# Taking a graph attention layer's scores from the unnormalised rows, with the normalisation applied to the scores

## The chip, the cores and the metric

The kernel runs on one core of one Trainium2 chip. The metric is the time of the whole program on the device in microseconds (us), the median of several executions. Lower is better.

## The reference, cut to what matters

The input x has 4096 rows of 128 numbers, adj is a 4096 x 4096 matrix of zeros and ones. Four residual layers follow each other: a first attention layer, 30 rounds of a small feed-forward layer, a second attention layer and a mixture of 16 experts. The second attention layer is the one that the change touches:

```python
def _layernorm(x, axis=-1, eps=1e-05):
    m = jnp.mean(x, axis=axis, keepdims=True)
    v = jnp.var(x, axis=axis, keepdims=True)
    return (x - m) / jnp.sqrt(v + eps)

def _L1_gnn_ref(h, adj, a):
    wh1 = h @ a[:f]
    wh2 = h @ a[f:]
    e = jax.nn.leaky_relu(wh1 + wh2.T, negative_slope=0.2)
    e = jnp.where(adj > 0, e, -9e15)
    attention = jax.nn.softmax(e, axis=1)
    return attention @ h
...
x = x + _L1_gnn_ref(_layernorm(x, axis=-1), adj, L1_gnn_a)
x = x + _L1_ffn_ref(_layernorm(x, axis=-1)[None], ...)[0]
```

So with h the normalised rows, every row needs two scores, h times each half of a. A row of adj without any one gets the plain mean of all rows of h.

## The kernel before, in words

The 4096 rows lie in SBUF as X, 32 blocks of 128 rows by 128 numbers (NB = 32 blocks, NG = 8 groups of GB = 4 blocks). Each engine has an instruction stream of its own, written out in program order; semaphores are the only coupling. Every stage is one block of code, and a new block starts on all engines together.

The stages around the change are three blocks of code.

The first (lines 948 to 1092) may be called the score stage. VectorE (DVE) measures the rows (L1054, L1057), computes y = 1/sqrt(variance + eps) of all rows (L1059 and the helper `emit_rsqrt`, L100 to L107) and writes the normalised rows H = (X - mean) * y, one block at a time (L1062). After every fourth block it raises `h_ready`. TensorE (PE) turns the four blocks of H (L999), ScalarE (ACT) copies the turned blocks to SBUF (L1036), and PE multiplies them with the two halves of a (L1005, a result of 2 columns per block). VectorE takes the scores `ab` (L1067) and reduces them (L1070 to L1072), PE spreads the two maxima over the partitions (L1011), VectorE makes the arguments of the exponentials (L1074 to L1081), ACT applies them (L1039, L1041), and PE spreads the factor alpha over the partitions (L1026), which ACT copies out (L1048). Between L1011 and L1026 PE sums all 32 blocks of H with a matrix of ones (L1015); VectorE takes that sum as `total`, the mean of h (L1090).

The second (lines 1100 to 1196) holds a slow path for scores that lie far apart, behind a branch on the value `far`.

The third (from line 1244 on) holds the attention itself and then the experts. The attention runs in 4 super steps of 32 steps. In step j ACT turns a slice of the stored mask into bf16 (L1369), VectorE multiplies it with the factors (L1731, 128 x 1024), and PE multiplies the scaled rows hB of block j with it in two matrix products of 512 columns, four records in the trace (L1503). VectorE may run 3 steps ahead of PE (the buffer `pairs` has 3 slots), ACT 3 steps ahead of VectorE. In super step 0 VectorE also makes the scaled rows: before steps 0, 4, 8 and so on it multiplies 4 blocks of H with the factor `near` (`scaled`, L1603, L1606). hB and H are the same memory. The later super steps also finish the rows of the super step before, and route them to experts.

PSUM has 8 banks; super step 0 accumulates in banks 0 and 1, super step 1 in banks 2 and 3, and bank 3 held the sum of L1015 before.

Of the kernel before, what the change touches and what calls it, by code (L numbers as in the profile page):

```python
# [16 lines left out]
ALU = mybir.AluOpType  # L17
# [92 lines left out]
def network(nc, x, adj_t, wq, wk, wv, a0, ln_w, ln_b, wf, bf, a1, gate_w, gate_b, w1, w2, w3, out):  # L110
    with ExitStack() as ctx:
        def sb(name, shape, dt):
            return ctx.enter_context(nc.sbuf_tensor(name, shape, dt))
# [821 lines left out]
        aw = sb("aw", [P, 2], F32)  # L935
        ab = sb("ab", [P, 2, NB], F32)
# [10 lines left out]
        near, gamma = FF[:, 0, :], FF[:, 1, :]  # L947
        with ExitStack() as c3:
# [6 lines left out]
            h_ready = sem3("g_h_ready")  # L955
            hT_psum = sem3("g_hT_psum")
            hT_ready = sem3("g_hT_ready")
# [32 lines left out]
            def _(pe):  # L990
                pe.wait_ge(aw_in, 16)
                for u in range(NG + 1):
                    if u < NG:
                        pe.wait_ge(h_ready, u + 1)
                        if u >= 2:

                            pe.wait_ge(hT_ready, u - 1)
                        for b in range(GB):
                            last = pe.transpose(ps[:, u % 2, b * P:(b + 1) * P], H[:, u * GB + b, :], ident[:, :])  # L999
                        last.then_inc(hT_psum, 1)  # L1000
                    if u >= 1:
                        pe.wait_ge(hT_ready, u)
                        for b in range(GB):
                            k = (u - 1) * GB + b
                            last = pe.matmul(ps[:, 2, 2 * k:2 * k + 2], hT[:, (u - 1) % 2, b * P:(b + 1) * P],  # L1005
                                             aw[:, :], start=True, stop=True)
                        last.then_inc(ab_psum, 1)

                pe.wait_ge(b_max, 2)
# [4 lines left out]
                for b in range(NB):  # L1014
                    last = pe.matmul(ps[:, 3, 0:D], ones[:, :], H[:, b, :], start=(b == 0), stop=(b == NB - 1))  # L1015
                last.then_inc(th_psum, 1)
# [14 lines left out]
            def _(act):  # L1031
                for u in range(NG):
                    act.wait_ge(hT_psum, u + 1)
                    if u >= 2:
                        act.wait_ge(ab_psum, u - 1)
                    act.activation(hT[:, u % 2, :], ps[:, u % 2, :], ACT.Copy).then_inc(hT_ready, 1)  # L1036
# [14 lines left out]
            def _(dve):  # L1051
# [48 lines left out]
        with ExitStack() as c5:  # L1100
# [22 lines left out]
            def _(act):  # L1123
                with act.If(is_far(act) > 0):
                    with act.Fori(0, NG) as g:
                        for b in range(GB):
                            r = g * GB + b

                            act.wait_ge(far_done, r + 1)
# [9 lines left out]
            def _(pe):  # L1139
                with pe.If(is_far(pe) > 0):  # L1140
                    with pe.Fori(0, NB) as r:
                        pe.wait_ge(far_done, r + 1)
# [21 lines left out]
            def _(dve):  # L1164
                with dve.If(is_far(dve) > 0):
                    dve.tensor_copy(ident_bf[:, :], ident[:, :]).then_inc(far_done, 1)
                    with dve.Fori(0, NB) as r:
                        lk = Chain(dve, far_chain, r * FC)

                        dve.wait_ge(far_done, r + 1)  # L1170
# [21 lines left out]
                        dve.memset(marks[:, 13:14], 0.0).then_inc(far_done, 1)  # L1192
                    dve.memset(FF[:, :, :], 1.0)
                    dve.memset(alpha[:, :], 1.0)
                    dve.memset(a_bc[:, :, :, :], 1.0).then_inc(far_done, 1)
                    dve.wait_ge(far_done, NB + 2)
# [47 lines left out]
        with ExitStack() as c4:  # L1244
# [14 lines left out]
            near_s = gate_sems(c4, "n")  # L1259
            w_in6 = sem4("w_in6")  # L1260
# [26 lines left out]
            LAST = NSUP * NB  # L1287
            ACT_TURNS = 26
# [164 lines left out]
            def _(pe):  # L1453
# [409 lines left out]
```

## Time and profile before

| | |
|---|---|
| median of 3 runs | 1279.73 us (1279.0 to 1281.06) |
| the profiled execution | 1278.65 us |
| its span in the profile | 1276.9 us |
| PE busy | 1003.5 us (79%) |
| DVE busy | 1044.0 us (82%) |
| ACT busy | 790.9 us (62%) |
| score stage, from its first instruction to its last | 781.1 to 829.2 us |
| second block, up to the first instruction of the third | 829.2 to 835.2 us |
| super step 0 on PE | from 837.7 us |

The profile cuts the span into 40 slices of 31.9 us. A digit is the busy share of an engine in tenths; in the row PEclk it is the TensorE clock that was granted, in tenths of the full 2.4 GHz. The score stage is the slice with PEclk 6 and its neighbour:

```profile
PE   1699999458777777777777773979999989998990
DVE  5857778889999999999999999168898999863443
ACT  0457777358877787787877771255555545574550
PEclk9899999869999999999999996689999999999995
```

A row of the timeline gives the start, the time from the first start to the last end of the instructions merged in it, the engine, the line, what it writes and reads, and how many there are; in brackets stands the idle time of the engine before them and what ended it. PEld is TensorE's loading of the stationary operand, which can lie beside the matrix product.

### The profile page before, as it was taken

Reading aid. Unit: us, or ns where it says so; the run is one execution under the profiler, and the core shown is the slowest. Engines: PE = TensorE matmul, PEld = TensorE weight load, DVE = VectorE, ACT = ScalarE, POOL = GpSimd, SP = SyncE. Lnnn points to the kernel's source line nnn. Section 1 sums busy time; section 2 is a strip of 40 time slices with the busy share of each in tenths; the row PEclk is TensorE's granted clock in tenths of the full one; section 3 lists DMA queues with packets and bytes.
Section 4 is the critical chain, followed back from the end, with each engine's and each line's share of the span. In section 5 each row is a group of like instructions: output and inputs, shape, how many; then the busy total and the mean of one; then the engine's idle time right before and its main releaser. Section 6 shows DMA issues by size and latency. Waiting matters only on the chain. (4 is left out here: it accounts for less than half of the span.)

```text
span 1276.9 us, 23438 instructions
## 1 busy us (share of the span) xinstructions
PE 1003.5 (79%) x5691; PEld 688.1 (54%) x5691; DVE 1044.0 (82%) x4316; ACT 790.9 (62%) x1325; POOL 470.6 (37%) x419
## 2 busy tenths in 40 slices
PE   1699999458777777777777773979999989998990
PEld 1555555246666666666666663934444434555660
DVE  5857778889999999999999999168898999863443
ACT  0457777358877787787877771255555545574550
POOL 0000000076656656565655650000006060667651
PEclk9899999869999999999999996689999999999995
DMA  5189999499999700000000000000025011123317
GB/s 177 54 305 396 374 388 384 148 205 205 207 206 208 133 0 0 0 0 0 0 0 0 0 0 1 1 2 1 0 71 161 3 38 28 45 78 90 84 40 198
DMA packets 129215, 135.03 MB, mean 106 GB/s; under 512 B 7637, under 2 KB 108633, under 8 KB 129152
## 3 DMA queue, kind: packets, MB, share of 16 engines
q1 hardware_dynamic: 116128, 121.62, 36.0%
q0 software_dynamic: 4576, 8.47, 2.0%
q10 hardware_dynamic: 8448, 4.20, 1.2%
q8 instruction: 28, 0.46, 0.2%
q14 instruction: 35, 0.29, 0.1%
HBM read 85.36 MB, written 49.87 MB: 106 GB/s over the span
## 5 line engine op out<-in xcount | busy, mean ns | idle before, releaser
L614 POOL TENSOR_TENSOR work<-work 128x512 f32<-128x512 f32 x240 | 302.5, 1272 | 207.1 <-ACT work L571 202.5
L655 DVE SCALAR_TENSOR_TENSOR work<-ps,work 128x128 f32<-128x128 f32 x928 | 282.2, 341 | 0.2 <-issue 0.2
L541 PE MATMUL ps<-ident,work 128*128 128x128 f32 x960 | 153.9, 290 | 155.0 <-ACT work L580 151.0
L549 PE MATMUL ps<-wz,work 128*128 128x128 f32 x1920 | 246.1, 281 | 3.5 <-DVE X L671 2.2
L1503 PE MATMUL ps<-work 128*128 128x512 f32 x512 | 232.6, 602 | 18.8 <-DVE work L1731 18.6
L549 PEld LDWEIGHTS ps<-wz,work 128*128 128x128 f32 x1920 | 232.4, 194 | 7.3 <-issue 2.5
L680 DVE BATCH_NORM_STATS2 ps<-work 128x6 f32<-128x128 f32 x960 | 216.1, 286 | 3.7 <-ACT work L580 3.7
L571 ACT ACTIVATE work<-work 128x512 f32<-128x512 f32 x240 | 150.9, 630 | 103.4 <-DVE work L655 82.7
L541 PEld LDWEIGHTS ps<-ident,work 128*128 128x128 f32 x960 | 102.6, 142 | 200.7 <-ACT work L580 117.2
L1369 ACT ACTIVATE work<-mask 128x1024 bf16<-128x1024 int8 x128 | 133.5, 1056 | 97.1 <-DVE work L1731 90.6
L1731 DVE SCALAR_TENSOR_TENSOR work<-work,FF 128x1024 f32<-128x1024 f32 x128 | 163.2, 1281 | 19.4 <-PE ps L1503 18.4
L316 PE MATMUL ps<-work,conn 128*128 128x385 bf16 x1024 | 173.2, 329 | 7.2 <-DVE conn L385 5.6
L1503 PEld LDWEIGHTS ps<-work 128*128 128x128 f32 x512 | 94.0, 191 | 139.2 <-issue 107.0
L580 ACT ACTIVATE work<-work 128x512 f32<-128x512 f32 x240 | 147.0, 630 | 22.4 <-POOL work L614 22.4
L255 ACT ACTIVATE mask<-work 128x1024 int8<-128x1024 int32 x128 | 132.3, 1053 | 34.0 <-DMA work<-in_adj_dram 33.5
L316 PEld LDWEIGHTS ps<-work,conn 128*128 128x128 bf16 x1024 | 97.9, 98 | 82.3 <-DVE conn L385 9.1
L587 ACT ACTIVATE work<-ps 128x512 f32<-128x512 f32 x240 | 128.2, 584 | 0.2
L385 DVE TENSOR_SCALAR conn<-work 128x1024 bf16<-128x1024 int32 x128 | 88.3, 691 | 47.8 <-PE ps L316 46.6
L929 POOL DMA_INDIRECT xs_d<-work x48 | 60.0, 1250 | 97.6 <-DVE work L912 77.8
L1446 POOL DMA_INDIRECT y_d<-mask x79 | 77.0, 975 | 42.0 <-ACT mask L1405 23.5
L606 POOL MEMSET work<- 128x2080 f32 x1 | 1.8, 1831 | 245.8 <-POOLq L167 245.8
L1752 DVE TENSOR_TENSOR mask<-mask,ps 128x256 f32<-128x256 f32 x79 | 33.1, 421 | 70.7 <-ACT mask L1391 70.4
(240 smaller groups left out, 1067.4 us busy)
## 6 DMA issues: line engine op xcount, KB each, us to landing
work<-in_adj_dram SPq DMA_DIRECT2D x128, 512.0 KB, 5.7
xs_d<-work SPq DMA_DIRECT2D x36, 1040.0 KB, 16.9
mask<-xs_d SPq DMA_DIRECT2D x79, 65.0 KB, 1.8
mask<-in_L_ffn_w_dram SPq DMA_DIRECT2D x2, 2048.0 KB, 11.6
mask<-y_d ACTq DMA_DIRECT2D x16, 256.0 KB, 5.3
out_dram<-X SPq DMA_DIRECT2D x8, 256.0 KB, 4.7
y_d<-mask POOLq DMA_INDIRECT x79, 2.2
xs_d<-work POOLq DMA_INDIRECT x48, 2.6
```

What stands on the lines that cost most here:

```text
L255: act.activation(mask_at(g, c), stage[:, n % NS, :, :], ACT.Sign).then_inc(mask_done, 1)
L316: last = pe.matmul(ps[:, 4 * h + b, 0:VW], conn[:, c % NCONN, j, b * P:(b + 1) * P], split[:, c * JT + j, :], start=(c + j == 0), stop=(c ...
L541: last = pe.transpose(ps[:, 4 + g % 2, b * P:(b + 1) * P], sN[:, g % 4, b, :], ident[:, :])
L549: last = pe.matmul(ps[:, g % 4, b * D:(b + 1) * D], sT[:, g % 4, b, :], wz[:, :], start=True, stop=True)
L571: act.activation(tN[:, g % 2, :, :], hN[:, rows(g), :], ACT.Tanh, scale=1.0 / UP).then_inc(t_ready, 1)
L580: act.activation(sN[:, g % 4, :, :], hN[:, rows(g), :], ACT.Silu, scale=1.0 / UP).then_inc(s_ready, 1)
L614: pool.tensor_tensor(hN[:, rows(g), :], hN[:, rows(g), :], tN[:, g % 2, :, :], ALU.add).then_inc(g_ready, 1)
L655: ins = dve.scalar_tensor_tensor(hN[:, g * GB + b, :], ps[:, g % 4, b * D:(b + 1) * D], y, c100, ALU.mult, ALU.add)
L680: dve.bn_stats(fst[:, p // 2, (p % 2) * PB + c, :], sN[:, g % 4, b, :]).then_inc(stats, 1)
L1369: act.activation(m_bf[:, k % SLOTS, :, :], mask_v[:, s * SUP:(s + 1) * SUP, j, :], ACT.Relu).then_inc(m_ready, 1)
L1503: last = pe.matmul(ps[:, 2 * (s % 2) + h, :], hB[:, j, :], pairs[:, k % SLOTS, h * GR:(h + 1) * GR], start=(j == 0), stop=(j == NB - 1))
L1731: dve.scalar_tensor_tensor(pairs[:, k % SLOTS, :], a_bc[:, s % 2, :, :].rearrange("p h i -> p (h i)"), gamma[:, j:j + 1], m_bf[:, k % SLOT ...
```

## The change

PE no longer waits for H in the score stage. It turns the blocks of X themselves as soon as a has arrived, and multiplies the turned blocks with a. Since h = (x - m) * y for a row with mean m, the score is y * (x times a) - m * y * (sum of a). VectorE computes the columns y and m * y, gets the two sums of a from a new small matrix product (L1006 of the changed kernel), and applies both to the 128 x 64 raw scores with four operations on 128 x 32. H is not written any more. The mean of h is taken as a product of y (spread over 128 columns as the stationary operand) with the blocks of X, less the mean of m * y: blocks 0 to 7 before the maxima are spread, 8 to 13 after, and one block after each of the first 18 steps of super step 0, where VectorE adds the second part to `total` before step 24. The scaled rows hB are made from X directly, block by block, one per step of super step 0 (scale_b = y * near). The slow path makes H for itself.

```diff
+        MEAN_IN_LOOP = 14
+        def mean_of(pe, blocks):
+            for b in blocks:
+                last = pe.matmul(ps[:, 3, 0:D], y_col[:, b:b + 1].broadcast_to([P, P]), X[:, b, :],
+                                 start=(b in (0, MEAN_IN_LOOP)),
+                                 stop=(b in (MEAN_IN_LOOP - 1, NB - 1)))
+            return last
...
             def _(pe):
                 pe.wait_ge(aw_in, 16)
+                pe.matmul(ps[:, 5, 64:66], ones[:, :], aw[:, :], start=True, stop=True).then_inc(aw_psum, 1)
                 for u in range(NG + 1):
                     if u < NG:
-                        pe.wait_ge(h_ready, u + 1)
...
-                            last = pe.transpose(ps[:, u % 2, b * P:(b + 1) * P], H[:, u * GB + b, :], ident[:, :])
+                            last = pe.transpose(ps[:, u % 2, b * P:(b + 1) * P], X[:, u * GB + b, :], ident[:, :])
...
+                pe.wait_ge(y_done, 1)
+                mean_of(pe, range(0, 8))
                 pe.wait_ge(b_max, 2)
...
                 last.then_inc(b_all, 1)
-                for b in range(NB):
-                    last = pe.matmul(ps[:, 3, 0:D], ones[:, :], H[:, b, :], start=(b == 0), stop=(b == NB - 1))
-                last.then_inc(th_psum, 1)
+                mean_of(pe, range(8, MEAN_IN_LOOP))
+                pe.matmul(ps[:, 5, 0:1], ones[:, :], shift[:, 1:2], start=True, stop=True).then_inc(th_psum, 1)
...
                 emit_rsqrt(dve, ch.link, v_col, y_col, t_col, u_col, 2)
-                for b in range(NB):
-                    ins = dve.tensor_scalar(H[:, b, :], X[:, b, :], mv[:, b, 0:1], y_col[:, b:b + 1],
-                                            ALU.subtract, ALU.mult)
-                    if b % GB == GB - 1:
-                        ins.then_inc(h_ready, 1)
+                dve.tensor_tensor(t_col, mv[:, :, 0], y_col, ALU.mult).then_inc(y_done, 1)
+                dve.wait_ge(y_done, 1)
+                ch.add(dve.tensor_reduce(shift[:, 1:2], t_col, AX_X, ALU.add))
+                dve.wait_ge(aw_psum, 1)
+                ch.link(dve.tensor_scalar(shift[:, 0:1], ps[:, 5, 64:65], -1.0, None, ALU.mult))
+                ch.link(dve.tensor_scalar(aw_all[:, 1:2], ps[:, 5, 65:66], -1.0, None, ALU.mult))
+                ch.link(dve.tensor_scalar(u_col, t_col, aw_all[:, 1:2], None, ALU.mult))
+                ch.link(dve.tensor_scalar(t_col, t_col, shift[:, 0:1], None, ALU.mult))
                 dve.wait_ge(ab_psum, NG)
-                dve.tensor_copy(ab[:, :, :], ps[:, 2, 0:2 * NB].rearrange("p (b k) -> p k b", k=2)).then_inc(
-                    ab_taken, 1)
+                raw = ps[:, 2, 0:2 * NB].rearrange("p (b k) -> p k b", k=2)
+                ch.link(dve.tensor_tensor(ab[:, 1, :], raw[:, 1, :], y_col, ALU.mult))
+                ch.add(dve.tensor_tensor(ab[:, 0, :], raw[:, 0, :], y_col, ALU.mult))
+                ch.link(dve.tensor_tensor(ab[:, 1, :], ab[:, 1, :], u_col, ALU.add))
+                dve.tensor_tensor(ab[:, 0, :], ab[:, 0, :], t_col, ALU.add).then_inc(ab_taken, 1)
...
+                dve.wait_ge(f_out, 1)
+                ch.add(dve.tensor_tensor(scale_b[:, :], y_col, near, ALU.mult))
                 dve.wait_ge(th_psum, 1)
-                ch.link(dve.tensor_scalar(total[:, :], ps[:, 3, 0:D], 1.0 / N, None, ALU.mult))
-                dve.wait_ge(f_out, 1)
+                ch.link(dve.tensor_scalar(shift[:, 0:1], ps[:, 5, 0:1], 1.0 / N, None, ALU.mult))
+                ch.link(dve.tensor_scalar(total[:, :], ps[:, 3, 0:D], 1.0 / N, shift[:, 0:1], ALU.mult, ALU.subtract))
...
+                        if s == 1 and j == 0:
+                            pe.wait_ge(mean_taken, 1)
...
-                        if s == 0 and j % GB == 0:
-                            pe.wait_ge(hB_ready, 2 * (j // GB + 1))
+                        if s == 0:
+                            pe.wait_ge(hB_ready, j + 2)
                         pe.wait_ge(p_ready, k + 1)
...
                         last.then_inc(used, 1)
+                        if MEAN_IN_LOOP <= MEAN_IN_LOOP + k < NB:
+                            last = mean_of(pe, (MEAN_IN_LOOP + k,))
+                            if MEAN_IN_LOOP + k == NB - 1:
+                                last.then_inc(mean_psum, 1)
...
-                def scaled(g):
-                    blocks = slice(g * GB, (g + 1) * GB)
-                    dve.tensor_tensor(hB[:, blocks, 0:DEN], H[:, blocks, 0:DEN],
-                                      near[:, blocks].unsqueeze(2).broadcast_to([P, GB, DEN]),
-                                      ALU.mult).then_inc(hB_ready, 1)
-                    dve.tensor_copy(hB[:, blocks, DEN], near[:, blocks]).then_inc(hB_ready, 1)
+                def scaled(b):
+                    dve.tensor_scalar(hB[:, b, 0:DEN], X[:, b, 0:DEN], mv[:, b, 0:1], scale_b[:, b:b + 1],
+                                      ALU.subtract, ALU.mult).then_inc(hB_ready, 1)
...
-                        if s == 0 and j % GB == 0:
-                            scaled(j // GB)
+                        if k == 0:
+                            dve.tensor_copy(hB[:, :, DEN], near).then_inc(hB_ready, 1)
+                            scaled(0)
+                        if s == 0 and j + 1 < NB:
+                            scaled(j + 1)
+                        if s == 0 and j == MEAN_TAKE:
+                            dve.wait_ge(mean_psum, 1)
+                            dve.scalar_tensor_tensor(total[:, :], ps[:, 3, 0:D], 1.0 / N, total[:, :], ALU.mult,
+                                                     ALU.add).then_inc(mean_taken, 1)
```

The rows below show the order of instructions on PE around the mean of h, at the end of the score stage: first before (L1005 scores, L1011 maxima, L1015 mean, L1026 alpha).

```order
L999 MATMUL ps<-ident,work 128x128 x4
L1005 MATMUL ps<-aw,conn 128x2 x8
L1011 MATMUL ps<-ident,bm 128x128 x2
L1015 MATMUL ps<-work,ones 128x128 x32
L1026 MATMUL ps<-ident,alpha 128x128 x16
```

And in the changed kernel (L1013 turns X, L1019 scores, L956 the mean, L1027 maxima, L1041 alpha):

```order
L1013 MATMUL ps<-ident,X 128x128 x4
L1019 MATMUL ps<-aw,conn 128x2 x8
L956 MATMUL ps<-X,col 128x128 x8
L1027 MATMUL ps<-ident,bm 128x128 x2
L956 MATMUL ps<-X,col 128x128 x6
L1031 MATMUL ps<-shift,ones 128x1
L1041 MATMUL ps<-ident,alpha 128x128 x16
```

Of the 32 blocks of the mean 14 are left here, 8 of them ahead of the maxima. The other 18 stand in super step 0 on PE, one after the two products of each step; its start in the changed kernel:

```order
L1483 UNCONDITIONAL_BRANCH
L1537 MATMUL ps<-work 128x512 x2
L956 MATMUL ps<-X,col 128x128
L1537 MATMUL ps<-work 128x512 x2
L956 MATMUL ps<-X,col 128x128
```

On VectorE the start of super step 0 before (L1603 and L1606 scaled rows, L1731 the factors times the mask):

```order
L1598 UNCONDITIONAL_BRANCH
L1603 TENSOR_TENSOR work<-work,FF 128x4x127
L1606 COPY work<-FF 128x4
L1731 SCALAR_TENSOR_TENSOR work<-work,FF 128x1024 x4
L1603 TENSOR_TENSOR work<-work,FF 128x4x127
L1606 COPY work<-FF 128x4
```

And in the changed kernel (L1759 and L1640 scaled rows, L1773 the factors times the mask):

```order
L1636 UNCONDITIONAL_BRANCH
L1759 COPY work<-FF 128x32
L1640 TENSOR_SCALAR work<-X,mv,scale_b 128x127 x2
L1773 SCALAR_TENSOR_TENSOR work<-work,FF 128x1024
L1640 TENSOR_SCALAR work<-X,mv,scale_b 128x127
L1773 SCALAR_TENSOR_TENSOR work<-work,FF 128x1024
```

What stood once before every fourth step is now spread, one block ahead of each step.

## Rows read from the trace of the kernel before

**Rows 1.** The waits from 781 to 836 us, longest first (total us, times, longest):

```profile
PE ps L999 <- DVE work L1062: 16.2, 1, 16.2
DVE ab L1067 <- PE ps L1005: 13.1, 1, 13.1
...
DVE total L1090 <- PE ps L1015: 7.5, 1, 7.5
```

**Rows 2.** Timeline of PE in the score stage:

```profile
793.41 2.04 PE L999 MATMUL ps<-ident,work 128*128 128x128 f32 x8 [16.20 <-DVE work L1062]
...
812.70 0.78 PE L1005 MATMUL ps<-aw,conn 128*128 128x2 f32 x3
814.32 1.22 PE L1011 MATMUL ps<-ident,bm 128*128 128x128 f32 x4 [0.84 <-DVE bm L1072]
815.34 9.67 PE L1015 MATMUL ps<-work,ones 128*128 128x128 f32 x64
824.85 3.74 PE L1026 MATMUL ps<-ident,alpha 128*128 128x128 f32 x32
```

**Rows 3.** Timeline of DVE, same stage:

```profile
791.92 0.19 DVE L107 SCALAR_TENSOR_TENSOR col<-col 128x32 f32<-128x32 f32 x1
792.14 8.29 DVE L1062 TENSOR_SCALAR work<-X,mv,col 128x128 f32<-128x128 f32 x32
813.51 0.22 DVE L1067 COPY ab<-ps 128x64 f32<-128x64 f32 x1 [13.08 <-PE ps L1005]
813.77 0.19 DVE L1070 TENSOR_REDUCE bm<-ab 128x1 f32<-128x32 f32 x1
815.58 0.42 DVE L1074 TENSOR_REDUCE bm<-ps 128x2 f32<-128x256 f32 x1 [1.32 <-PE ps L1011]
```

**Rows 4.** Timeline of ACT, same stage:

```profile
816.53 0.23 ACT L1039 ACTIVATE alpha<-alpha 128x32 f32<-128x32 f32 x1 [4.33 <-DVE alpha L1078]
...
828.62 0.60 ACT L1048 ACTIVATE work<-ps 128x512 f32<-128x512 f32 x1 [0.29 <-PE ps L1026]
```

**Rows 5.** The load of a: its issue, and the time to landing:

```profile
781.06 0.35 SPq L975 DMA_DIRECT2D aw<-in_L_gnn_a_dram  x1
...
DMA to landing us min/median/max: 1.7/1.7/1.7
```

**Rows 6.** Windows: length, busy PE, PEld, DVE, ACT, POOL, PEclk, DMA, GB/s:

```profile
809.00:813.50 4.50, 4.47 (x22) 4.39 (x22) 0.00 (x0) 1.88 (x2) 0.00 (x0) 0.50 0.00 0
...
819.00:820.00 1.00, 1.00 (x6) 1.00 (x6) 0.00 (x0) 0.00 (x0) 0.00 (x0) 0.50 0.00 0
820.00:821.00 1.00, 1.00 (x10) 1.00 (x9) 0.00 (x0) 0.00 (x0) 0.00 (x0) 0.86 0.00 0
...
840.00:841.00 1.00, 1.00 (x2) 0.34 (x1) 0.00 (x0) 1.00 (x2) 0.00 (x0) 0.62 0.00 0
846.00:860.00 14.00, 14.00 (x34) 6.18 (x33) 11.45 (x13) 8.68 (x9) 0.00 (x0) 1.00 0.00 1
```

**Rows 7.** Timeline: the mean's records at either clock level:

```profile
815.13 2.04 PEld L1015 LDWEIGHTS ps<-work,ones 128*128 128x128 f32 x9
...
821.83 3.18 PE L1015 MATMUL ps<-work,ones 128*128 128x128 f32 x27
```

**Rows 8.** The chain of waits, 836 to 905 us (start, us, what):

```profile
835.20 1.06 ACT work L1369
...
837.72 65.26 PE ps L1503 x148
902.98 0.44 PE ps L1465 x4
```

**Rows 9.** Timeline of DVE in super step 0:

```profile
835.22 0.69 DVE L1603 TENSOR_TENSOR work<-work,FF 128x508 f32<-128x508 f32 x1 [9.81 <-PEq L1100]
...
836.29 3.67 DVE L1731 SCALAR_TENSOR_TENSOR work<-work,FF 128x1024 f32<-128x1024 f32 x3 [0.30 <-ACT work L1369]
...
848.16 1.28 DVE L1731 SCALAR_TENSOR_TENSOR work<-work,FF 128x1024 f32<-128x1024 f32 x1 [0.43 <-PE ps L1503]
```

More of the change, by code:

```diff
@@ L935, in network @@
         aw = sb("aw", [P, 2], F32)
+        aw_all = sb("aw_all", [P, 2], F32)
+        scale_b = sb("scale_b", [P, NB], F32)
+        shift = sb("shift", [P, 2], F32)
         ab = sb("ab", [P, 2, NB], F32)
@@ L954, in network @@
             aw_in = sem3("aw_in")
-            h_ready = sem3("g_h_ready")
-            hT_psum = sem3("g_hT_psum")
-            hT_ready = sem3("g_hT_ready")
+            xT_psum = sem3("g_xT_psum")
+            xT_ready = sem3("g_xT_ready")
+            aw_psum = sem3("aw_psum")
+            y_done = sem3("y_done")
             ab_psum = sem3("ab_psum")
@@ L991, in _ @@
                 pe.wait_ge(aw_in, 16)
+                pe.matmul(ps[:, 5, 64:66], ones[:, :], aw[:, :], start=True, stop=True).then_inc(aw_psum, 1)
                 for u in range(NG + 1):
                     if u < NG:
-                        pe.wait_ge(h_ready, u + 1)
                         if u >= 2:
-                            pe.wait_ge(hT_ready, u - 1)
+                            pe.wait_ge(xT_ready, u - 1)
                         for b in range(GB):
-                            last = pe.transpose(ps[:, u % 2, b * P:(b + 1) * P], H[:, u * GB + b, :], ident[:, :])
-                        last.then_inc(hT_psum, 1)
+                            last = pe.transpose(ps[:, u % 2, b * P:(b + 1) * P], X[:, u * GB + b, :], ident[:, :])
+                        last.then_inc(xT_psum, 1)
                     if u >= 1:
-                        pe.wait_ge(hT_ready, u)
+                        pe.wait_ge(xT_ready, u)
                         for b in range(GB):
@@ L1032, in _ @@
                 for u in range(NG):
-                    act.wait_ge(hT_psum, u + 1)
+                    act.wait_ge(xT_psum, u + 1)
                     if u >= 2:
                         act.wait_ge(ab_psum, u - 1)
-                    act.activation(hT[:, u % 2, :], ps[:, u % 2, :], ACT.Copy).then_inc(hT_ready, 1)
+                    act.activation(hT[:, u % 2, :], ps[:, u % 2, :], ACT.Copy).then_inc(xT_ready, 1)
                 act.wait_ge(c_in, 1)
@@ L1127, in _ @@
                             r = g * GB + b
-                            act.wait_ge(far_done, r + 1)
+                            act.wait_ge(far_done, r + (NB + 1))
                             m = mask_v[:, bass.ds(g, 1), :, b * P:(b + 1) * P].rearrange("p o j i -> p (o j) i")
@@ L1141, in _ @@
                     with pe.Fori(0, NB) as r:
-                        pe.wait_ge(far_done, r + 1)
+                        pe.wait_ge(far_done, r + (NB + 1))
                         for j in range(NB):
@@ L1165, in _ @@
                 with dve.If(is_far(dve) > 0):
+                    for b in range(NB):
+                        dve.tensor_scalar(H[:, b, :], X[:, b, :], mv[:, b, 0:1], y_col[:, b:b + 1],
+                                          ALU.subtract, ALU.mult).then_inc(far_done, 1)
+                    dve.wait_ge(far_done, NB)
                     dve.tensor_copy(ident_bf[:, :], ident[:, :]).then_inc(far_done, 1)
@@ L1168, in _ @@
                         lk = Chain(dve, far_chain, r * FC)
-                        dve.wait_ge(far_done, r + 1)
+                        dve.wait_ge(far_done, r + (NB + 1))
                         dve.wait_ge(far_b_psum, r + 1)
@@ L1192, in _ @@
                         dve.memset(marks[:, 13:14], 0.0).then_inc(far_done, 1)
+                    dve.tensor_copy(scale_b[:, :], y_col)
                     dve.memset(FF[:, :, :], 1.0)
@@ L1195, in _ @@
                     dve.memset(a_bc[:, :, :, :], 1.0).then_inc(far_done, 1)
-                    dve.wait_ge(far_done, NB + 2)
+                    dve.wait_ge(far_done, 2 * NB + 2)
         HID = 256
@@ L1259, in network @@
             near_s = gate_sems(c4, "n")
+            mean_psum = sem4("mean_psum")
+            mean_taken = sem4("mean_taken")
             w_in6 = sem4("w_in6")
@@ L1287, in network @@
             LAST = NSUP * NB
+            MEAN_TAKE = 24
             ACT_TURNS = 26
```

## The prediction

> **What bounds the kernel now.** I read the waits first, then the timelines of PE, DVE and ACT from 781 to 837 us, the granted clock there, and last the chain of waits in super step 0.
>
> In the waits the reader is to see two long ones that mirror each other: PE's first turn stands 16.2 us for the normalised rows, then VectorE stands 13.1 us for PE's scores [rows 1]. So in the score stage the two work one after the other. From its first turn to its last score PE is busy without a pause, 793.41 to 812.70 + 0.78 = 813.48, or 20.1 us [rows 2], and at a granted clock of 0.50, the lower level of 1.2 GHz, though it is busy all the time [rows 6]. The third wait, 7.5 us for the sum L1015, is VectorE's, but the same 9.67 us of sum stand between the maxima and alpha on PE [rows 1, 2]: alpha's argument is ready at 816.5 [rows 4], its spreading starts only at 824.85. ACT's last copy ends at 828.62 + 0.60 = 829.22 and ends the stage [rows 4].
>
> In super step 0 the chain is PE alone: L1503 for 65.26 us without a gap, at clock 1.00 after the first 3 us [rows 6, 8]. VectorE has 0.43 us of idle time a step for PE [rows 9]. Work put on PE there costs its full price, work on VectorE costs nothing while it fits.
>
> **Part 1: turning X instead of H.** PE needs only a. Its load is issued at 781.06 and lands 1.7 us later, 782.8 [rows 5]. One small product (two records, about 0.2 us each at this clock) goes ahead; I start the turns at 783.3. They are the same instructions in the same mix, so I give them the same 20.1 us at the same clock, to 803.4. That is 10.1 us earlier. VectorE's 8.29 us of normalising (L1062) go. They are replaced by six small operations from 792.14 on, under 1.5 us at the 0.22 us from one dependent small operation to the next (791.92 to 792.14), hidden until 803.4 [rows 3].
>
> **Part 2: the correction of the scores.** One copy, 813.51 to 813.77 = 0.26 us, becomes four operations of which three follow on one another: 3 x 0.22 + 0.09 = 0.75 us [rows 3]. This lies on the path: +0.5 us. The maxima are ready at 803.4 + 0.75 + (814.32 - 813.77 = 0.55) = 804.7 [rows 2, 3].
>
> **Part 3: the mean's first 8 blocks.** They stand ahead of the maxima on PE; what queues behind them is L1027, for which VectorE waits, and behind that alpha. At the lower clock the weight loads of L1015 follow each other by (2.04 - 0.33) / 8 = 0.213 us, at the full clock its products by (3.18 - 0.28) / 26 = 0.112 us [rows 7]; 0.33 and 0.28 are the length of the last one. 8 blocks are 16 records: 3.4 us, to 806.8, so the maxima start 2.1 us after they could.
>
> **Part 4: from the maxima to alpha.** As before: 814.32 to 815.58 = 1.26 us until VectorE has them [rows 2, 3], 815.58 to 816.53 + 0.23 = 1.18 us until alpha is ready [rows 3, 4], 809.2. PE meanwhile needs 815.34 - 814.32 = 1.0 us for the maxima [rows 2], then 6 blocks, 12 records: 1.3 us at the full clock, 2.6 us at the lower, and two records for the shift, 0.2 to 0.4. That ends between 809.3 and 810.8. I take 810.0 for the start of alpha. The clock before rose in 820 to 821, with the products of 128 columns running since 814.3 [rows 2, 6]; now such products run since 803.4, so by the same distance it rises near 809 to 810 and alpha runs at the full clock. The rest is then 829.22 - 824.85 = 4.4 us [rows 2, 4]: the stage ends at 814.4, 14.8 us earlier.
>
> In between: the second block has the same branch, not taken before (nothing runs between 829.22 and 835.20 [rows 4, 8]); I cost it at its 6.0 us, give or take 0.5 for the longer code skipped.
>
> **Part 5: 18 blocks in super step 0.** 36 records. The nearest row is in the loop itself: four turns of 128 columns between products of 512 take 0.44 us, 0.11 each [rows 8]. The same price as L1015 at full clock, 0.112 [rows 7]. 36 x 0.112 = 4.0 us, all on the path. From below 36 x 0.107 (four L1503 records of 0.43 us hold four times the columns, 1.72 us a step, the 0.43 idle and 1.28 busy of [rows 9]) = 3.9. From above: a weight load of 0.19 us (6.18 us for 33 [rows 6]) laid bare at each record adds 6.8: 10.9. I take 4.0, the row in the loop.
>
> The Trainium skill, TensorE: Matmul & The Clock Gate, section "The mechanism", says that a weight load overlaps products in flight only when it goes to other rows of the array, which speaks for the upper end here, where each takes all 128 rows. Rows 8 disagree: four loads and turns in 0.44 us. The same page, "Back-to-back issue gap", has about 81 ns per product in a stream of pairs with 128 columns: 36 x 0.081 = 2.9 us and a time 1.1 us lower. Rows 7 show 0.112, so the measurement decides.
>
> **Part 6: the scaled rows.** VectorE did 4 blocks in 0.69 + 0.17 us [rows 9]; now each step has one of 8.29 / 32 = 0.26 us [rows 3]. 1.20 (the distance in (3.67 - 1.28) / 2) + 0.26 = 1.46 us a step against PE's 1.72, or 1.94 with a block of the mean: PE's time hides it. If that cover went, 32 x 0.26 less 8 x 0.8 = 2 us. At the start, one copy and two blocks, about 0.7 us from 835.22, lie beside ACT's first 1.06 us from 835.20 [rows 8, 9]. The operation on `total` before step 24 waits for a block that PE did in step 17; super step 1's wait for it is 8 steps later. Both cost nothing.
>
> **Sum.** -10.1 + 0.5 + 2.1 (maxima behind 8 blocks) = the maxima at 806.8 against 814.3, 7.5 earlier. From there to alpha 3.2 us instead of 824.85 - 814.32 = 10.5: 7.3 more. -14.8 + 4.0 = -10.8. The later super steps and the experts are only moved. Against the profiled execution, 1278.65, this gives 1267.85; the median of the runs shown is 1.08 above that execution, so 1279.73 - 10.8 = 1268.9.
>
> **Rivals.**
> A. The clock rises later and alpha runs at the lower level: (0.213 - 0.112) x 32 = 3.2 us more, and 0.7 for the last blocks of the mean: 1272.8. For it: 20 us of turns and scores never raised it. Against: the sum of 128 columns did, and here it runs from 803.4 with one short break. 18%.
> B. The weight loads lie bare in the loop: 36 x 0.19 = 6.8 more, 1275.7. For it: a load takes longer, 0.19 us [rows 6], than the 0.112 us from record to record. Against: rows 8. 7%.
> C. With PE at work from 783 the clock rises during the turns: 20.1 us halve, the scores come at about 794.0, and the time is up to 9.4 us lower, 1259.5. Against: clock 0.50 in the same mix for 20 us [rows 6]. 4%.
> D. Slower. The mechanism is the clock in super step 0. PE enters it at the lower level after 9.1 us idle (824.85 + 3.74 = 828.59 to 837.72), and rises in 840 to 841 [rows 2, 6, 8]; each further us at that level loses 0.5 us. The price reaches the gain of 10.8 after 21.6 further us. Held for all 32 steps (32 x 1.72 + 4.0 = 59 us of work, 1.5 lost already) it costs 57 us: 1326. For it: a busy PE stayed low for 20 us [rows 6]. Against: that was with products of 2 columns, and the loop's are 512 and 128. 3%.
> E. The change does not do what it says, since the start of the turns is held by something else than a, or VectorE's extra block a step delays the factors: half the gain at least would be left out, 1277 to 1280. The load of a is the only other wait before L999, which speaks against it. 3%.
>
> **How the numbers follow.** My forecast has 65%, with 1267 to 1271 as its own range. 1266.0 to 1273.5 takes in A, and leaves out B, C, D and E, 17%. A change under 0.2% (2.6 us) can't be told from none here. Faster: forecast, A, B, C and a little of E, 0.94. Within 0.2%: most of E and B and A together, 0.03. Slower: D, 0.03.
>
> **What would show it.** Right: PE's first turn at 783 to 784, clock 0.50 and 20 us to the last score; the maxima at about 807, alpha at 810, first factor product of super step 0 at 822 to 823; records of the mean in the loop 0.11 us apart and steps of 1.94 us for 18 steps, 1.72 after; VectorE idle still before each L1773. Wrong: turns that start later than 785, a mean record with a gap before the next 512 columns, or PE waiting in super step 0 on L1640 or L1773.

## The result, and the profile after

The changed kernel takes 1265.98 us (median of 5 runs, 1263.79 to 1266.71) against 1279.0 us for the kernel before, measured beside it (5 runs, 1278.26 to 1281.06). The ratio is 0.9894, with a 95% interval of 0.9883 to 0.9905: 13.0 us faster. The forecast was 10.8 us and 1268.9, with a range from 1266.0 up; the time fell just below it. Direction and most of the mechanism were right, but the sum lacked a term of 3.7 us, and the range had no case for it. That the time came out so near the range all the same is luck: three small terms the other way, 1.3, 0.4 and 0.3 us, stood against the 3.7. And this 3.7 is not what the change computes but where its code happens to lie, as the padded runs below show; the kernel before gains 3.2 us from such a shift alone.

The waits of the changed kernel, 781 to 822 us (total us, times, longest):

```profile
DVE ab L1086 <- PE ps L1019: 11.4, 1, 11.4
...
PE ps L1006 <- DMA aw<-in_L_gnn_a_dram: 7.4, 1, 7.4
...
DVE work L1759 <- PEq L1123: 5.3, 1, 5.3
...
DVE bm L1095 <- PE ps L1027: 2.5, 1, 2.5
```

The wait of 16.2 us for normalised rows and that of 7.5 us for the sum [rows 1] are gone. PE waits for the load of a alone. VectorE still waits 11.4 us for the scores; the stage now belongs to PE.

The timeline of PE in the score stage (start, time of the merged instructions, engine, line, shapes, count, idle time before):

```profile
784.49 0.59 PE L1006 MATMUL ps<-aw,ones 128*128 128x2 f32 x2 [7.45 <-DMA aw<-in_L_gnn_a_dram]
784.94 1.95 PE L1013 MATMUL ps<-ident,X 128*128 128x128 f32 x8
...
801.60 3.41 PE L1019 MATMUL ps<-aw,conn 128*128 128x2 f32 x16
804.87 3.54 PE L956 MATMUL ps<-X,col 128*128 128x128 f32 x16
808.24 0.61 PE L1027 MATMUL ps<-ident,bm 128*128 128x128 f32 x4
808.69 1.50 PE L956 MATMUL ps<-X,col 128*128 128x128 f32 x12
810.03 0.28 PE L1031 MATMUL ps<-shift,ones 128*128 128x1 f32 x2
810.17 3.82 PE L1041 MATMUL ps<-ident,alpha 128*128 128x128 f32 x32
819.42 3.75 PE L1537 MATMUL ps<-work 128*128 128x512 f32 x4 [5.43 <-DVE work L1773]
```

From 784.49 to alpha's end there is no pause on PE. The turns and scores take 20.07 us (784.94 to 801.60 + 3.41), as before [rows 2].

The turns began 3.44 us after VectorE's first measurement (781.50), where 2.2 were forecast, because the load of a took longer than its 1.7 us. The changed kernel's load, and the packets of instructions that moved between its issue and its landing (781.46 to 784.46):

```profile
DMA to landing us min/median/max: 3.0/3.0/3.0
q8 instruction: 1, 0.02, 1.9%
```

In the kernel before no such packet lies in that stretch. So it is in every trace of this case that has this load (the names are those of the runs below): 3.0 to 3.5 us in the five with a packet (the changed kernel, a_late, a_one, a_warm, a_front), 1.7 to 1.8 us in the six without (the kernel before, its three padded versions, b_scaled, a_pad64). That the packet causes the delay is likely, not shown.

ACT closes the stage:

```profile
814.03 0.60 ACT L1063 ACTIVATE work<-ps 128x512 f32<-128x512 f32 x1 [0.30 <-PE ps L1041]
816.90 4.92 ACT L1400 ACTIVATE work<-mask 128x1024 bf16<-128x1024 int8 x5 [2.28 <-PEq L1123]
```

It ends at 814.63 where it ended at 829.22 [rows 4]. The third block follows 2.27 us later, at 816.90. Before, it followed 5.98 us later, at 835.20 [rows 8]. That difference was not in the forecast. It is in one instruction, PE's branch over the slow path. In the kernel before (engine, line, count, duration in ns, start):

```profile
L1140 PEldq COMPARE_BRANCH  x1: 4011/4011/4011, 830.8 to 830.8; - x1
```

and in the changed kernel:

```profile
L1163 PEldq COMPARE_BRANCH  x1: 369/369/369, 816.2 to 816.2; - x1
```

The DMA view of the kernel before in the stretch 830.8 to 834.8, which is the branch, has these two packets (count, MB, share of the engines):

```profile
q8 instruction: 1, 0.02, 1.6%
q14 instruction: 1, 0.01, 0.7%
```

The same view of the changed kernel from 814.7 to 816.9 has no packet at all. So before, instructions were loaded while PE stood in its branch, and after they were not. The same two packets lie in the long branches of b_pad64, b_pad256, a_pad64 and b_scaled, and none in the short one of b_pad160.

Super step 0 in the chain of waits of the changed kernel (start, us, what):

```profile
823.61 2.52 PE ps L1537 x4
826.13 0.22 PE ps L956 x2
826.35 1.72 PE ps L1537 x4
828.07 0.22 PE ps L956 x2
...
857.39 32.62 PE ps L1537 x76
890.01 0.44 PE ps L1496 x4
```

A step is 1.94 us with a block of the mean and 1.72 without, as forecast. From its start to the first turn of the results (37 steps, the last five in super step 1) it lasts 890.01 - 819.42 = 70.59 us, against 65.26 before [rows 8]: 5.33 more, where 4.0 were forecast. The windows say why (length, busy PE, PEld, DVE, ACT, POOL, PEclk, DMA, GB/s):

```profile
804.90:808.00 3.10, 3.10 (x16) 3.10 (x16) 1.13 (x7) 0.00 (x0) 0.00 (x0) 0.50 0.02 5
808.00:810.20 2.20, 2.20 (x22) 2.20 (x21) 1.20 (x6) 0.23 (x1) 0.00 (x0) 0.99 0.00 0
...
819.40:825.00 5.60, 5.58 (x8) 2.61 (x9) 4.58 (x7) 3.87 (x5) 0.00 (x0) 0.50 0.00 1
825.00:840.00 15.00, 15.00 (x48) 7.69 (x47) 10.99 (x15) 7.81 (x8) 0.00 (x0) 1.00 0.01 1
```

The clock was at its lower level for the first 5.6 us of the super step; before it rose after 3.0 us [rows 6]. Half of the 2.6 us is the missing 1.3.

The two spans, stage by stage, each stretch from the timelines. The stage is counted from VectorE's first measurement, 781.10 before and 781.50 after.

| stretch | forecast, us | measured, us |
|---|---|---|
| up to the first measurement | 0 | +0.4 |
| score stage (48.12 before, 33.13 after) | -14.8 | -15.0 |
| second block (5.98 before, 2.27 after) | 0, give or take 0.5 | -3.7 |
| third block up to PE's first step (2.52 and 2.52) | 0 | 0 |
| super step 0, 18 blocks of the mean | +4.0 | +4.0 |
| super step 0, clock | 0 | +1.3 |
| the rest | 0 | +0.3 |
| sum | -10.8 | -12.7 |

### The profile page after: what moved, and what is told of

The parts are those of the page before. It is cut to its first block and busy times, and to the rows that moved or that the text cites. A ratio compares the mean times of both kernels' runs of the same rounds, so it can differ in the third digit from the quotient of the medians.

```text
span 1264.2 us, 23462 instructions
## 1 busy us (share of the span) xinstructions
PE 1003.6 (79%) x5695; PEld 687.4 (54%) x5695; DVE 1041.0 (82%) x4313; ACT 790.4 (63%) x1325; POOL 470.4 (37%) x419
## 5 line engine op out<-in xcount | busy, mean ns | idle before, releaser
L1537 PE MATMUL ps<-work 128*128 128x512 f32 x512 | 236.7, 605 | 15.3 <-DVE work L1773 15.0
L1773 DVE SCALAR_TENSOR_TENSOR work<-work,FF 128x1024 f32<-128x1024 f32 x128 | 163.4, 1281 | 21.1 <-PE ps L1537 19.1
L1794 DVE TENSOR_TENSOR mask<-mask,ps 128x256 f32<-128x256 f32 x79 | 33.1, 420 | 70.6 <-ACT mask L1422 69.4
## 6 DMA issues: line engine op xcount, KB each, us to landing
xs_d<-work SPq DMA_DIRECT2D x36, 1040.0 KB, 16.2
```

What stands on the lines that cost most here:

```text
L1537: last = pe.matmul(ps[:, 2 * (s % 2) + h, :], hB[:, j, :], pairs[:, k % SLOTS, h * GR:(h + 1) * GR], start=(j == 0), stop=(j == NB - 1))
L1773: dve.scalar_tensor_tensor(pairs[:, k % SLOTS, :], a_bc[:, s % 2, :, :].rearrange("p h i -> p (h i)"), gamma[:, j:j + 1], m_bf[:, k % SLOT ...
```

## The experiments

The kernels of one group ran on one chip beside the kernel before, whose median was 1277.91 us in the first group, 1280.01 in the second and 1279.27 in the third. So I compare ratios to the kernel before; 0.001 is 1.3 us. Each ratio has an interval of its own, so a difference between two of them is sure to 2 or 3 us only, and the traces carry the finer readings.

### The branch: where does it get shorter?

Three kernels of the first group add instructions to PE's stream ahead of the branch. Each is a pair of waits on the load of a, long true. For 64 of them in the kernel before:

```diff
-                pe.wait_ge(aw_in, 16)
+                for _ in range(128):
+                    pe.wait_ge(aw_in, 16)
                 for u in range(NG + 1):
```

> The kernel before, with 64 more instructions in PE's stream of the score stage, each a pair of waits on the load of a (already true), where PE stands 16 us idle for the normalised rows. Theory (code position): in the kernel before, PE's branch over the slow path lasted 4.01 us, with a 16 KB load of instructions inside it, and in the changed kernel 0.37 us with none. Where the branch's target lies against the blocks of instructions that are at hand decides it; a block of 16 KB is 256 instructions of 64 bytes by my estimate, and 64 more push the branch of the kernel before into the next block. Expected: branch about 0.4 us, second block 2.3 us instead of 6.0, time 3.6 us below before, about 1275.4. The Trainium skill, Runtime: NRT & Kernel Launch, section Instruction fetch mechanics, has instructions fetched in blocks of 16 KiB and a stall where a taken branch's target is outside the two blocks held. Rival (the change itself shortened the branch, by its shorter wait or by what PE did before it): branch 4.0 us, time as before. Rival (chance of an execution): no rule in any of these runs.

Ratio 1.0006 (0.9996 to 1.0016), and PE's branch:

```profile
L1141 PEldq COMPARE_BRANCH  x1: 3392/3392/3392, 828.8 to 828.8; - x1
```

The expectation failed. Either the position did not matter, or 64 was not the step that reaches a good one.

The same with 512 waits, 256 more instructions:

> The kernel before, with 256 more instructions of the same kind at the same place (about 13 us of PE's 16 us of idle time at 50 ns each). Code position: the branch lies one whole block further on, at the same place in its block, so it takes 4.0 us again and the time is that of before, 1279.0 (plus up to 1 us if the waits reach past the idle time). Rival (any added instructions make the branch short): 0.4 us and 3.6 us faster. Rival (the change itself): 4.0 us too; b_pad64 tells it from code position.

Branch:

```profile
L1141 PEldq COMPARE_BRANCH  x1: 3356/3356/3356, 847.8 to 847.8; - x1
```

Long, as code position and the rival of the change itself both say; that any added instructions would shorten it is out. The time was far off, though: ratio 1.0147 (1.0128 to 1.0166), 18 us slower. The waits cost 0.11 us each and not 0.05: the first turn came 29.5 us after VectorE's first measurement instead of 12.3.

And 64 more in the changed kernel, spread where PE has work queued:

```diff
                         last.then_inc(xT_psum, 1)
+                        for _ in range(16):
+                            pe.wait_ge(aw_in, 16)
                     if u >= 1:
```

> The changed kernel, with 64 more instructions in PE's stream of the score stage, 8 after each group of turns, where PE's array has a backlog. Code position: the branch moves back to where it was in the kernel before, and takes about 4.0 us instead of 0.37, the second block 6.0 us; time 3.6 us above the changed kernel plus up to 2 us for the waits that aren't hidden: 1269.6 to 1271.6. Rival (the change itself shortened the branch): 0.37 us, and the time 1266.0 to 1268.

Ratio 0.9919 (0.9900 to 0.9938) against 0.9894 (0.9883 to 0.9905) of the changed kernel, 3.2 us slower, though the intervals touch. The branch:

```profile
L1165 PEldq COMPARE_BRANCH  x1: 3492/3492/3492, 813.3 to 813.3; - x1
```

The branch settles the larger half: the change's own code, with nothing altered but 64 idle instructions ahead of the branch, has the long one again. The rival "the change itself shortened it" falls. The time alone would not have settled it. It came out at 1266.35 us (1268.6 by the ratio), below the expected 1269.6 to 1271.6, and the spans are equal, 1264.0 against 1264.2. In the trace the second block is 3.1 us longer (5.40 against 2.27), but the load of a lands after its old time again,

```profile
DMA to landing us min/median/max: 1.7/1.7/1.7
```

so the turns begin 2.17 us after the first measurement and not 3.44, and super step 0 is 1.4 us shorter by the clock (69.16 against 70.59). The branch and the load of a went opposite ways with the same shift of the code. What stayed open was why 64 did nothing in the kernel before. By the code, the changed kernel stands some 64 instructions ahead of the kernel before (14 blocks of the mean instead of 32, 4 instructions each, plus the new small ones). With the blocks of 256 of the first expectation, an estimate, that is the same as 192 behind it, so I tried 160:

```diff
-                pe.wait_ge(aw_in, 16)
+                for _ in range(192):
+                    pe.wait_ge(aw_in, 16)
                 for u in range(NG + 1):
...
                         last.then_inc(hT_psum, 1)
+                        for _ in range(16):
+                            pe.wait_ge(aw_in, 16)
```

> The kernel before with 160 more instructions (pairs of waits, already true) in PE's stream of the score stage: 96 where PE waits for the normalised rows, 64 after the groups of turns. What is open: 64 and 256 more left PE's branch at 3.4 us, and 64 more in the changed kernel took it from 0.37 to 3.49. By code position in a block of 256 instructions (my estimate from loads of 16 KB and 64 bytes an instruction) the changed kernel stands about 64 instructions before the kernel before, that is 192 after it; the branch is short where it and its target, some 384 instructions on, lie in two adjoining blocks, half of all positions. 160 more lie in the middle of that half: expected 0.4 us, second block 2.3 us instead of 6.0. The pads take 0.11 us each (seen with 256), so the 96 end within PE's 12 us of idle time, and the time is 3 to 3.6 us under before. Rival (only the changed kernel's code makes the branch short): 3.4 to 4.0 us, time as before.

Ratio 0.9975 (0.9965 to 0.9984), 3.2 us faster than the kernel before, by instructions that do nothing:

```profile
L1143 PEldq COMPARE_BRANCH  x1: 456/456/456, 829.6 to 829.6; - x1
```

The second block took 2.4 us instead of 6.0. So in these runs the length of the branch goes by the place of PE's code and not by what the change computes: 0 and 64 and 256 more are long in the kernel before, 160 is short; 0 is short and 64 long in the changed one. All of them agree with one half of the positions in a block of 256 being good. The size of 256 is an estimate, and no run here fixes it closer.

### The early start, undone

```diff
                 pe.matmul(ps[:, 5, 64:66], ones[:, :], aw[:, :], start=True, stop=True).then_inc(aw_psum, 1)
+                pe.wait_ge(y_done, 1)
                 for u in range(NG + 1):
```

> The changed kernel, with PE's first turn of X waiting for y (the start of the turns undone, nothing else). Theory: PE is busy without a pause from its first turn to alpha, so each us of a later start is a us of the stage. The turns began at 784.94 and would begin about 0.1 us after the column m * y is written at 792.7, so 7.9 us later; the stage and the time grow by the same, less up to 1.3 us if the clock rises at another place: 1272.6 to 1274, branch unchanged at 0.37. Rival (the gain lies in what was taken off VectorE and out of the sum, not in the early start): less than 3 us slower.

1273.45 us, ratio 0.9963 (0.9952 to 0.9975) against 0.9894: 8.8 us slower. The waits name the one that was put back:

```profile
PE ps L1014 <- DVE col L1077: 7.3, 1, 7.3
```

Counted from VectorE's first measurement the turns began 7.8 us later in the trace, and the span was 7.7 us longer. The stage grew by more, 9.3 us (42.42 against 33.13), because the clock rose later in it: the 8 blocks, the maxima and the 6 blocks took 6.7 us from the first block to alpha against 5.3. Super step 0 gave 0.9 us of it back (69.68 against 70.59). So the early start of PE is worth its length, give or take 1.5 us of clock. No run undid the other large part of the stage's gain, the 18 blocks taken from between the maxima and alpha; it is read from the timeline alone (1.9 us from the maxima to alpha against 10.5). The branch stayed at 0.37 us, with one instruction more.

### The mean's blocks in super step 0

The kernel leaves out 17 of the 18 blocks, so its mean for rows without neighbours is incomplete; the last one stays:

```diff
-                        if MEAN_IN_LOOP <= MEAN_IN_LOOP + k < NB:
+                        if MEAN_IN_LOOP + k == NB - 1:
...
```

> The changed kernel without 17 of the 18 blocks of the mean in super step 0 (so the mean used for rows without neighbours is incomplete). Theory: PE bounds super step 0, and each block costs its 0.224 us: 3.8 us faster, about 1262.2; steps of 1.72 us throughout, VectorE's extra block a step still hidden. Rival (the blocks hide in gaps of PE, or VectorE with its scaled block a step would be the bound without them): under 1.5 us faster.

Ratio 0.9858 (0.9842 to 0.9875), 4.6 us faster than the changed kernel by the ratios, whose intervals reach 2.1 and 1.4 us to either side. By the spans it is 2.0, but that execution reached its first measurement 1.0 us later. The chain of waits has the price itself:

```profile
821.85 32.78 PE ps L1537 x71
854.63 0.22 PE ps L956 x2
854.85 32.62 PE ps L1537 x76
887.47 0.44 PE ps L1496 x4
```

From the start of the third block (818.14) to the first turn (887.47) 69.33 us, against 73.11 in the changed kernel: 3.78 us for 17 blocks, 0.22 each. VectorE with its scaled block a step did not become the bound.

### VectorE's scaled rows, that part alone

```diff
-                def scaled(g):
-                    blocks = slice(g * GB, (g + 1) * GB)
-                    dve.tensor_tensor(hB[:, blocks, 0:DEN], H[:, blocks, 0:DEN], ...)
-                    dve.tensor_copy(hB[:, blocks, DEN], near[:, blocks]).then_inc(hB_ready, 1)
+                def scaled(b):
+                    dve.tensor_scalar(hB[:, b, 0:DEN], H[:, b, 0:DEN], near[:, b:b + 1], 1.0,
+                                      ALU.mult, ALU.mult).then_inc(hB_ready, 1)
```

> The kernel before with only the last part of the change: scaled rows made block by block in super step 0, from H, one per step. Theory: PE bounds super step 0 and VectorE has 0.43 us a step to spare, so nothing changes: within 0.5 us of before, VectorE's idle time before L1731 about 0.4 us a step less where it waited before. Rival (one more VectorE instruction a step delays the factors): up to 8 us slower.

Ratio 1.0003 (0.9994 to 1.0013): nothing. The timeline of VectorE shows the cover, which is thinner than before [rows 9]:

```profile
846.85 0.28 DVE L1601 TENSOR_SCALAR work<-work,FF 128x127 f32<-128x127 f32 x1
847.37 1.28 DVE L1730 SCALAR_TENSOR_TENSOR work<-work,FF 128x1024 f32<-128x1024 f32 x1 [0.24 <-PE ps L1503]
```

0.24 us of idle time a step are left of 0.43, so a block a step takes 0.19 of it and not the 0.4 expected. PE's branch was long again here, 3.75 us, in the same place as in the kernel before.

### The clock at the start of super step 0

11 products that nobody reads, where PE waits for the first factors:

```diff
+                for b in range(11):
+                    pe.matmul(ps[:, 7, 0:D], ones[:, :], X[:, b, :], start=True, stop=True)
                 for s in range(NSUP):
```

> The changed kernel with 11 products of 128 columns into an unused bank at the start of the third block, where PE waits 2.5 us for the first factors (work added that nobody reads). Theory: they end before the first step (11 x 0.22 = 2.5 us), cost nothing, and PE is idle for only 2.9 us before them, so the clock does not fall to the lower level; it was there for the first 5.6 us of super step 0 and cost 2.8 us. Expected: 2.8 us faster, 1263.2, clock 1.00 from 816.9 on. Rival (the clock falls all the same in the 2.9 us, or with the first step): within 0.5 us of the changed kernel, 1266.

Ratio 0.9897 (0.9881 to 0.9914): no gain. The windows:

```profile
815.30:818.00 2.70, 0.00 (x0) 0.00 (x0) 0.00 (x0) 0.48 (x1) 0.00 (x0) 0.85 0.00 0
818.00:822.90 4.90, 4.82 (x22) 4.85 (x23) 4.44 (x8) 4.84 (x5) 0.00 (x0) 0.50 0.03 7
```

The clock had fallen before the products began at 818.1, with PE idle for 2.9 us. At the lower level they took 4.9 us and reached 2.4 us past the wait. The rival was right here.

The same place with 11 blocks of the mean that are needed anyway:

```diff
+                mean_of(pe, range(MEAN_IN_LOOP, MEAN_IN_LOOP + 11))
                 for s in range(NSUP):
...
-                        if MEAN_IN_LOOP <= MEAN_IN_LOOP + k < NB:
-                            last = mean_of(pe, (MEAN_IN_LOOP + k,))
+                        if MEAN_IN_LOOP + 11 <= MEAN_IN_LOOP + 11 + k < NB:
+                            last = mean_of(pe, (MEAN_IN_LOOP + 11 + k,))
```

> The changed kernel with 11 of the 18 blocks of the mean taken out of the steps and put at the start of the third block, in the 2.5 us in which PE waits for the first factors; 7 stay in steps 0 to 6. Theory: 11 x 0.224 = 2.5 us leave the path, and the clock stays up as in the run with added products (2.8 us): 5.3 us faster than the changed kernel, 1260.7. Rival (clock falls all the same): 2.5 us faster less up to 1 us, since at the lower level 11 blocks take 4.7 us and reach past the wait: 1264 to 1265.

1264.73 us, ratio 0.9881 (0.9865 to 0.9898), 1.7 us under the changed kernel by the ratios (the intervals overlap), 2.4 by the spans. In this execution the clock stayed up:

```profile
814.00:818.20 4.20, 1.30 (x12) 1.11 (x10) 0.00 (x0) 1.34 (x3) 0.00 (x0) 1.00 0.00 0
818.20:822.40 4.20, 2.83 (x23) 2.67 (x24) 3.75 (x8) 4.15 (x5) 0.00 (x0) 1.00 0.04 8
```

with 2.97 us of idle time against 2.94 with the added products, and the same instructions ahead of it: the same situation went either way. The gain is small for another reason, in the timeline of PE:

```profile
818.27 1.80 PE L956 MATMUL ps<-X,col 128*128 128x128 f32 x14 [2.97 <-PEq L1123]
821.36 1.16 PE L956 MATMUL ps<-X,col 128*128 128x128 f32 x8 [1.29 <-issue]
822.36 1.88 PE L1538 MATMUL ps<-work 128*128 128x512 f32 x4
```

PE stood 1.29 us (820.07 to 821.36) for nothing that the profile shows; the factors of the first step were ready at 820.6. Three packets of instructions moved between 818.2 and 819.5, and none during the 1.29 us, so what held PE there stays open.

### Towards a version that beats both

The load of a is issued and awaited in the stage before:

```diff
                 sp.wait_ge(zero_out, 16 * (SLOTS_E // (FILL * P)))
+                sp.dma_start(aw[:, :], a1).then_inc(aw_in, 16)
+                sp.wait_ge(aw_in, 16)
...
             def _(pe):
-                pe.wait_ge(aw_in, 16)
```

> The changed kernel with the load of a issued in the stage before, so that PE need not wait for it. Theory: the turns began 3.44 us after VectorE's first measurement and all of PE's work follows without a pause, so they begin 3.1 us earlier and the time falls by 3.1 us: ratio to before 0.987, branch unchanged at 0.37 (one instruction fewer). Rival (the stage is then held by VectorE's y): y is ready 11.0 us after the first measurement and PE needs it at 20.4, so no.

1263.12 us, ratio 0.9876 (0.9857 to 0.9895): 2.3 us under the changed kernel by the ratios (the intervals overlap), 3.4 by the spans, 3.1 expected. The turns began 0.43 us after VectorE's first measurement instead of 3.44, and the stage ended 3.06 us earlier.

With 7 blocks of the mean at the start of the third block as well:

> The early load of a, and 7 blocks of the mean at the start of the third block (11 stay in the steps). With 11 there, 1.3 us were lost to a load of instructions and the first step began 1.7 us after its factors; with 7 the records before that load fit into the wait. Theory: 3.1 us for the load, 2.3 us as measured with 11: 5.4 us under the changed kernel, ratio to before 0.9852, about 1260.6 where before is 1279.5. Rival (the clock decides: it falls in the idle time before the third block in this run as with the added products): 3.1 us and at most 1 more.

1262.37 us, ratio 0.9863 (0.9844 to 0.9882), whose interval ends just below that of the changed kernel (0.9883): 4.0 us faster than it. It is the best version, but 1.4 us short of what I expected. In the profiled execution the clock had fallen:

```profile
815.83 3.33 PE L959 MATMUL ps<-X,col 128*128 128x128 f32 x14 [2.93 <-PEq L1123]
818.95 3.34 PE L1538 MATMUL ps<-work 128*128 128x512 f32 x4
```

14 records in 3.33 us are the lower level. The rival, 3.1 us and at most 1 more, fits; the theory does not.

## Why the prediction was right or wrong, point by point

**The sentence that failed** is the one between Parts 4 and 5: "I cost it at its 6.0 us, give or take 0.5 for the longer code skipped." The second block took 2.3. The trace of the kernel before has the row, a branch of 4.01 us on PE against 0.05 to 0.06 on ACT and VectorE, and the forecast did not use it: it took the block from the last row of the stage to the first of the next, and 6 us of nothing for a constant. The change moves some 64 instructions out of PE's stream ahead of the branch over the slow path, and the forecast had no term and no rival for what that does. With -3.7 in the sum the forecast would have been 1265.2, 0.8 us under the measured median. The clock's +1.3 and the +0.4 ahead of the stage had no term either. The Trainium skill, Runtime: NRT & Kernel Launch, section "Instruction fetch mechanics", says that a taken branch whose target is outside the two blocks of 16 KiB at hand must wait for a load. The branches of 4.01, 3.39, 3.36 and 3.49 us against 0.37 and 0.46 agree with it.

**Part 1** was right in its mechanism, shown by a_late. The start of the turns was mis-sized: 3.44 us after VectorE's first measurement instead of 2.2, as the load of a took 3.0 us and not 1.7. Over the runs that issue the load there the first turn came 2.2 to 3.9 us after it, 2.2 in a_pad64, whose load took 1.7. The 20.1 us at the lower clock were right (20.07).

**Part 2**: 805.12 to 805.89 = 0.77 us, forecast 0.75.

**Part 3**: 16 records in 808.24 - 804.87 = 3.4 us, as forecast. VectorE's last row ahead of the maxima ends at 806.38,

```profile
806.20 0.18 DVE L1093 TENSOR_REDUCE bm<-negb 128x1 f32<-128x32 f32 x1
```

so the maxima waited 1.9 us behind the blocks, where 2.1 were forecast. That is not a loss by itself: PE is busy without a pause from the turns to alpha, so with the same work ahead of alpha another order would have saved nothing at the same clock. Blocks put behind alpha are another matter, and no run tried them.

**Part 4** was mis-sized the other way: 1.9 us from the maxima to alpha instead of 3.2, since the clock rose at 808.0 and not at 809 to 810. The late load (+1.2) and the early clock (-1.3) cancelled by luck, and the stage came out at -15.0 against -14.8. Rival A had the clock on the wrong side.

**Part 5** was right: 0.22 us a block by the chain, 0.22 by a_one. The weight loads stay hidden, so Rival B is out. The clock's 1.3 us came on top. The same stretch took 65.3, 65.4, 65.4, 66.5 and 66.7 us in the five traces with the code before (the kernel itself, b_pad160, b_scaled, b_pad64, b_pad256), and 69.2, 69.7, 70.6 and 70.6 in four with all 18 blocks in the loop (a_pad64, a_late, the changed kernel, a_early), which less 4.0 is 65.2 to 66.6. The two ranges are the same, so the clock's term belongs to the execution and not to the change.

**Part 6** was right, by b_scaled.

Rivals C, D and E did not happen: clock 0.50 through the turns, 1.00 from 825 on, turns that wait for a alone.

## What to carry to other kernels

Idle time across a branch or a change of blocks is not a constant: read the queue's own rows (the branch's duration, packets of instructions in it) before it goes into a sum at its old price. A change that adds or removes instructions ahead of a taken branch can win or lose 3 to 3.6 us by position alone (3.1 to 3.6 by the branches here), so an experiment with idle padding belongs beside any gain of that size. And where one engine is busy without a pause up to a point that others wait for, its start, the sum of its work ahead of that point and its clock count; the order of that work does not. This last is read from the timeline, no run here reordered anything.

## What the runs showed of the hardware that I had not expected

- PE's branch over its slow path: 3.4 to 4.0 us where two packets of instructions moved inside it (the kernel before, b_scaled, b_pad64, b_pad256, a_pad64), 0.37 to 0.46 where none did (b_pad160, the changed kernel and its other versions).
- A 1 KB load issued at the start of a block of code landed after 1.7 to 1.8 us with no packet of instructions beside it (six traces), after 3.0 to 3.5 us with one (five).
- A pair of already true waits costs PE 0.11 us (256 of them in b_pad256: the first turn 29.5 us after the first measurement).
- With 2.9 us of idle time on PE in each, the granted clock fell in a_warm and a_best and stayed at 1.00 in a_front, with the same instructions on PE ahead of it in a_warm and a_front.
